# One-hots of the low destination bits stored by the prologue and loaded by the ranking; seven of 16 edge columns placed by products

## The edit

`sort_edges` keeps the one-hots of four blocks (`KEPT`) in spare room, and a new ACT program stores each block, 512 KB, to DRAM. The ranking no longer makes `lo_hot`: its SP queue loads it beside the two rows it already loads for each block. `PLACED` goes from 5 to 7, so that 150 instead of 108 of the 391 columns are placed by products and 241 instead of 283 are scattered.

```diff
@@ -256,7 +256,8 @@
 TAIL = E - (P - 1) * RC
 BLK = 16
 N_BLK = -(-RC // BLK)
-PLACED, LAST_PLACED, FROM = 5, 3, 3
+KEPT = 4
+PLACED, LAST_PLACED, FROM = 7, 3, 3
 
 
 def columns_of(blk):
@@ -289,6 +290,7 @@
         self.part_f, self.total = b.part_f, sb("total", [P, NT])
         self.chunk_f = sb("chunk_f", [NT, NCH])
         self.lo_dram = b.dram("lo_rows", [RC, P], BF16)
+        self.lo_hots = b.dram("lo_one_hots", [N_BLK, P, BLK * P], BF16)
         self.dst_dram = b.dram("dst_rows", [RC, P], U16)
 
     def open_places(self, b, spare):
@@ -314,10 +316,10 @@
         self.chunk_hot = b.met[:, :, :].rearrange("p c w -> p (c w)").bitcast(BF16).rearrange("p (s c) -> p s c", c=NCH)
 
 
-def lo_one_hots(e, b, r, blk):
+def lo_one_hots(e, b, r, blk, made):
 
     n, c0 = columns_of(blk), blk * BLK
-    return e.tensor_tensor(r.lo_hot[:, blk % 2, 0:n, :], b.iota_b[:, :].unsqueeze(1).to_broadcast([P, n, P]),
+    return e.tensor_tensor(made[:, blk % KEPT, 0:n, :], b.iota_b[:, :].unsqueeze(1).to_broadcast([P, n, P]),
                            r.lo_b[:, c0:c0 + n].unsqueeze(2).to_broadcast([P, n, P]), ALU.is_equal)
 
 
@@ -328,6 +330,7 @@
     dst_loaded, rest_loaded, dve, made, pool = b.shared("load_1", 16 * 3)[0], *(b.sem(n) for n in ("edge_loaded", "edge_dve", "edge_made", "edge_pool"))
     hot_made, hot_used, counted, placed, starts = (b.sem(n) for n in ("h_hot_made", "h_hot_used", "h_counted", "h_placed", "h_starts"))
     filled, rows_turned, rows_kept, turn_in = b.sem("tails_filled"), b.sem("rows_turned"), b.sem("rows_kept"), b.sem("turn_in")
+    hots_stored = [b.counted(f"load_{k + 2}", 16 * len(range(k, N_BLK, KEPT))) for k in range(KEPT)]
     with ExitStack() as own, nc.Block() as block:
         sb = lambda n, s, d=F32: b.sb(n, s, d, own)
         names = ("src", "dst", "edge_type_16", "edge_type_8", "edge_weight")
@@ -344,6 +347,7 @@
         start = room[:, 3 * at:4 * at].rearrange("p (j t) -> p j t", j=BLK)
         room = room[:, 4 * at:4 * at + 4 * RC].rearrange("p (a k c) -> p a k c", a=2, k=2)
         top, low = room[:, 0].bitcast(I32), room[:, 1]
+        made_hots = spare.rearrange("p a n -> p (a n)")[:, 8 * NT * BLK + 8 * RC:][:, 0:KEPT * BLK * P].rearrange("p (k c q) -> p k c q", k=KEPT, c=BLK)
         low_code, high_code = room[:, 1, 0].bitcast(I32), room[:, 1, 1].bitcast(I32)
         chunks_i, chunks = sb("chunks_i", [P, NT], I32), sb("chunks", [P, NT])
         first, base = sb("first_chunk", [P, NT + 1]), sb("base", [P, NT])
@@ -378,6 +382,16 @@
             e.wait_ge(b.s_x, 16 * 5)
             b.wait_stores(e)
             e.wait_ge(b.s_fill, 16)
+
+        @block.scalar
+        def _(e):
+            for blk in range(N_BLK):
+                n = columns_of(blk)
+                e.wait_ge(hot_made, blk + 2)
+                e.dma_start(r.lo_hots[blk][:, 0:n * P], made_hots[:, blk % KEPT, 0:n, :].rearrange("p c q -> p (c q)")
+                            ).then_inc(hots_stored[blk % KEPT].sem, 16)
+            for k, s in enumerate(hots_stored):
+                e.wait_ge(*s.at(16 * len(range(k, N_BLK, KEPT))))
 
         @block.gpsimd
         def _(e):
@@ -437,9 +451,10 @@
             e.tensor_tensor(r.hi[:, :, :], tile_b[:, :].unsqueeze(1).to_broadcast([P, RC, NT]),
                             hi_b[:, :].unsqueeze(2).to_broadcast([P, RC, NT]), ALU.is_equal).then_inc(hot_made, 1)
             for blk in range(N_BLK):
-                if blk >= 2:
-                    e.wait_ge(hot_used, blk - 1)
-                lo_one_hots(e, b, r, blk).then_inc(hot_made, 1)
+                if blk >= KEPT:
+                    e.wait_ge(hot_used, blk - KEPT + 1)
+                    e.wait_ge(*hots_stored[blk % KEPT].at(16 * (blk // KEPT)))
+                lo_one_hots(e, b, r, blk, made_hots).then_inc(hot_made, 1)
                 if blk == 3:
                     e.wait_ge(rows_turned, 1)
                     for bank, kept in ((0, lo_turned), (1, dst_turned)):
@@ -501,7 +516,7 @@
                 e.wait_ge(hot_made, blk + 2)
                 for k in range(columns_of(blk)):
                     c = blk * BLK + k
-                    last = e.matmul(ps[:, 4, k * NT:(k + 1) * NT], r.lo_hot[:, blk % 2, k, :], r.hi[:, c, :],
+                    last = e.matmul(ps[:, 4, k * NT:(k + 1) * NT], made_hots[:, blk % KEPT, k, :], r.hi[:, c, :],
                                     start=(c == 0), stop=True, skip_group_check=True)
                 last.then_inc(hot_used, 1)
             e.wait_ge(hot_used, N_BLK)
@@ -522,7 +537,7 @@
         self.b, self.r, self.order, self.between = b, r, order, between
         sem = lambda n: b.sem(f"rank_{n}")
         self.row_in = [sem("row_in0"), sem("row_in1")]
-        self.lo_t_made, self.lo_hot_made = sem("lo_t_made"), sem("lo_hot_made")
+        self.lo_t_made = sem("lo_t_made")
         self.high, self.low = b.shared("act_1", N_BLK)[0], b.shared("dve_1", N_BLK)[0]
         self.looked, self.moved = b.shared("pe_1", N_BLK)[0], b.shared("pe_2", N_BLK)[0]
         self.ranked, self.multiplied, self.chosen = b.shared("dve_4", N_BLK)[0], b.shared("dve_2", N_BLK)[0], b.shared("dve_3", N_BLK)[0]
@@ -551,9 +566,11 @@
             if blk >= 2:
                 e.wait_ge(self.ranked, blk - 1)
                 e.wait_ge(self.lo_t_made, blk - 1)
+                e.wait_ge(self.moved, blk - 1)
             for t, dram in ((r.lo_row, r.lo_dram), (r.dst_row, r.dst_dram)):
                 e.dma_start(t[:, blk % 2, 0:n, :].rearrange("p c q -> p (c q)"),
                             on_all(dram[c0:c0 + n, :].rearrange("c q -> (c q)"))).then_inc(self.row_in[blk % 2], 16)
+            e.dma_start(r.lo_hot[:, blk % 2, 0:n, :].rearrange("p c q -> p (c q)"), r.lo_hots[blk][:, 0:n * P]).then_inc(self.row_in[blk % 2], 16)
             if blk == 1:
                 self.order.sync(e)
             self.between.sync(e, blk)
@@ -605,7 +622,7 @@
         b, r = self.b, self.r
         for blk in range(N_BLK):
             e.wait_ge(self.lo_t_made, blk + 1)
-            e.wait_ge(self.lo_hot_made, blk + 1)
+            e.wait_ge(self.row_in[blk % 2], 48 * (blk // 2 + 1))
             if blk:
                 e.wait_ge(self.multiplied, blk)
             e.wait_ge(self.low, blk + 1)
@@ -679,11 +696,10 @@
         def one_hots(blk):
 
             n, h = columns_of(blk), blk % 2
-            e.wait_ge(self.row_in[h], 32 * (blk // 2 + 1))
+            e.wait_ge(self.row_in[h], 48 * (blk // 2 + 1))
             if blk >= 2:
                 e.wait_ge(self.moved, blk - 1)
             e.tensor_scalar(r.lo_t[:, h, 0:n, :], r.lo_row[:, h, 0:n, :], r.part_f[:, :], None, ALU.is_equal).then_inc(self.lo_t_made, 1)
-            lo_one_hots(e, b, r, blk).then_inc(self.lo_hot_made, 1)
 
         one_hots(0)
         for blk in range(N_BLK):
```

## What the kernel has to compute

```python
e = edge_emb[edge_type]
x_src, x_dst = node_embeddings[src], node_embeddings[dst]
messages = (x_src + e) @ msg_W + msg_b
att_in = jnp.concatenate([x_src, x_dst, e, task_rep], axis=-1)
edge_weight = 1.0 + edge_scale * jnp.tanh(_gelu(att_in @ att_W1 + att_b1) @ att_W2 + att_b2)
messages = (messages * (1.0 + 0.5 * jnp.tanh(msg_gamma)) + msg_beta) * edge_weight
agg = jax.ops.segment_sum(messages, dst, num_segments=n_nodes)
...
x = _layernorm(x + _L0_gnn_ref(x, edge_index, edge_type_16, ...), axis=-1)
```

## Baseline

| | |
|---|---|
| median of 3 executions | 3634.98 us (3631.04 to 3635.08) |
| profiled execution, its time | 3634.52 us |
| profiled execution, span | 3632.7 us |
| busy over the span | PE 79%, DVE 73%, POOL 60%, ACT 53% |
| last one-hots of the prologue made | about 75 us |
| scatters of records, first to last start | 101.5 to 509.9 us |
| last index row of the ranking (`rows`) made | 436.9 us |
| first step of the decode | 515.9 us |

### Its profile

How to read it: one execution, slowest core, us unless ns; L and a number is a source line. 1 busy time by engine, 2 the same in 40 slices (tenths; PEclk the granted TensorE clock), 3 DMA queues, 4 the chain that set the end, 5 groups by cost and what they waited for, 6 DMA issues and landing times. The chain is left out here.

```text
span 3632.7 us, 59741 instructions
## 1 busy us (share of the span) xinstructions
PE 2852.6 (79%) x14869; PEld 1755.7 (48%) x14869; DVE 2641.7 (73%) x7559; ACT 1922.9 (53%) x6218; POOL 2197.2 (60%) x2264
## 2 busy tenths in 40 slices
PE   2578619999989699577777768599999998888885
PEld 1444305555556455354555535466666654333332
DVE  9899828999987455688888854599999955444444
ACT  0277705555552154377777743378887844333333
POOL 0687767777767532566666523677776312777774
PEclk9988859999999699699999989799999998565665
DMA  4334337888870488877776734777777634333335
GB/s 133 115 86 124 109 96 242 265 261 265 265 202 25 116 333 341 283 219 208 213 204 203 187 106 175 213 220 220 220 221 218 157 125 185 103 103 103 103 104 102
DMA packets 259351, 651.50 MB, mean 179 GB/s; under 512 B 65353, under 2 KB 114324, under 8 KB 252244
## 3 DMA queue, kind: packets, MB, share of 16 engines
q0 software_dynamic: 143184, 474.54, 44.1%
q1 hardware_dynamic: 115844, 173.14, 14.9%
HBM read 505.48 MB, written 145.31 MB: 179 GB/s over the span
## 5 line engine op out<-in xcount | busy, mean ns | idle before, releaser
L1976 POOL DMA_INDIRECT a_rows<-table,met x568 | 549.7, 968 | 280.9 <-issue 120.0
L3537 PE MATMUL ps<-rows_in,hot_w 128*128 128x256 f32 x832 | 444.8, 644 | 104.5 <-ACT hot_w L3499 57.6
L1275 POOL DMA_INDIRECT rows_in<-table,met x416 | 411.5, 989 | 144.1 <-issue 107.1
L3487 POOL DMA_INDIRECT rows_in<-table,met x416 | 403.9, 971 | 140.6 <-issue 120.0
L3562 DVE TENSOR_TENSOR xs<-xs,ps 128x256 f32 x416 | 175.3, 421 | 303.9 <-PE ps L3537 302.1
L778 POOL DMA_INDIRECT records<-rec,rows x283 | 323.5, 1143 | 101.7 <-issue 86.0
L3537 PEld LDWEIGHTS ps<-rows_in,hot_w 128*128 128x128 f32 x832 | 196.0, 289 | 353.4 <-ACT hot_w L3499 176.9
L3499 ACT ACTIVATE hot_w<-hot,met 128x128 f32<-128x128 f32 x416 | 166.8, 402 | 374.8 <-PE ps L3537 345.6
L2452 PE MATMUL ps<-a_rows,a_hot 128*128 128x260 f32 x1136 | 314.3, 402 | 23.5 <-DVE acc L2458 16.1
L1976 POOL DMA_INDIRECT xs<-table,met x264 | 255.6, 968 | 122.9 <-issue 54.5
L2458 DVE TENSOR_TENSOR acc<-acc,ps 128x520 f32 x416 | 287.5, 691 | 20.5 <-issue 15.0
(11 more groups left out here) (473 smaller groups left out, 6422.9 us busy)
## 6 DMA issues: line engine op xcount, KB each, us to landing
a_hot_t<-one_hots SPq DMA_DIRECT2D x104, 256.0 KB, 4.8
table<-stage SPq DMA_DIRECT2D x25, 1024.0 KB, 3.9
rows_in<-table,met POOLq DMA_INDIRECT x832, 3.8
dst_row<-slot_rows SPq DMA_DIRECT2D x52, 256.0 KB, 5.2
one_hots<-hot_t SPq DMA_DIRECT2D x52, 256.0 KB, 3.6
by_dst<-lo_rows SPq DMA_DIRECT2D x24, 512.0 KB, 4.6
by_dst<-dst_rows SPq DMA_DIRECT2D x24, 512.0 KB, 5.7
a_rows<-table,met POOLq DMA_INDIRECT x568, 3.8
```

Of the source, the lines that this page charges most:

```text
L1275: e.indirect_dma_start(self.rows[:, n % self.RING, 0:2 * D], None, self.table, bass.IndirectOffsetOnAxis(ap=self.b.met[:, n, R_SRC:R_SRC + ...
L1976: e.indirect_dma_start(self.row(n, 0, self.width), None, self.table, bass.IndirectOffsetOnAxis(ap=b.met[:, n, self.word:self.word + 1], ax ...
L3487: e.indirect_dma_start(self.rows[:, n % self.RING, :], None, self.table, bass.IndirectOffsetOnAxis(ap=self.b.met[:, n, R_REL:R_REL + 1], a ...
L3537: e.matmul(b.ps[:, n % self.BANKS, 0:D], self.hot_w[:, n % GRP_H, :], self.rows[:, n % self.RING, :], start=True, stop=True).then_inc(self ...
```

## A guess before measuring

GpSimd's scatters bound the kernel before the decode; with 61 us off them, ScalarE's scalings would, ending near 465 us. The decode then starts near 468 instead of 516, so 3635 - 47 = 3588 us, range 3570 to 3608.

## Timing with the edit

Faster: a run takes 1.4% less time than it did.

The changed kernel takes 3582.27 us (median of 4 runs, 3580.26 to 3584.02) against 3635.03 us before on the same chip: a ratio of 0.9859, 95% interval 0.9845 to 0.9873, or 52.8 us less. The prediction was 3588 us (3570 to 3608).

The account below looks back on a forecast made before the run.

Parts of the forecast that it names:

- the scatters were the limit before: Ranking, kernel before: GpSimd's scatters run without a gap until 510 us, VectorE's indices done at 437, decode starting at 515.9.
- The 55 us of builds: Ranking: VectorE loses 24 builds of one-hots at 2.28 us each, 55 us.
- the new limit: Ranking: ScalarE's scalings, 74 us more against some 69 us idle before, become the limit and end near 465 us.
- idle 15 us: Ranking: about 15 us of ScalarE's idle time is left after the added scalings.
- VectorE's blocks fall to about 12.7 us: Ranking: VectorE's time for a block falls from 14.1 to about 12.7 us.
- The 18 us for its extra one-hots: Ranking: VectorE pays about 18 us for the extra one-hots of placed columns.
- GpSimd alone would be done near 430: Ranking: with 42 fewer scatters, 61 us less, GpSimd alone ends near 430 us and stops being the limit.
- little shorter: Ranking: GpSimd's scatters, some stretched while VectorE builds, should run a little shorter; no size given.
- the store of one-hots in the prologue is nearly free: Prologue: 12.8 MB more stores cost VectorE 3 to 6 us of waiting, mostly offset by the build saved before the first indices.
- 47 us at the decode: Start of decode: near 468 instead of 516 us, 47 us earlier.
- the rest follows unchanged: From the decode to the end: nothing else changes, so the time is 3635 - 47 = 3588 us.
- The strongest way to lose: Ranking: TensorE falls to its lower clock, blocks take 20 us, placing ends near 590, about 3705 us; slower: 0.03.

## Afterwards

### Why the prediction was right

**Right: the scatters were the limit before.** The prediction said that GpSimd's scatters of edge records, running without a gap until 510 us while VectorE was done with their indices at 437, set the start of the decode. With the stored one-hots alone the 283 scatters still ran back to back, each took 1.023 instead of 1.143 us, which is 34 us, and the decode came 33 us and the end 36 us earlier. The 55 us of builds that VectorE gave up did not count for themselves: its last indices were out only 7 us sooner, and GpSimd waited for indices only before its first scatter, as before.

**The main cause of the 52.8 us.** The chain of scatters became shorter: 42 columns fewer at 1.44 us each (61 us), and about 0.11 us less for each of the 241 that stay (26 us), because VectorE no longer builds one-hots beside them. Some 32 of these 87 us went again, since GpSimd now waited 47.7 us for indices instead of 15.8; its last scatter started 54.8 us earlier. With seven placed columns alone the kernel took 3589.0 us, 44.7 less; with the stored one-hots alone 3598.1 us, 35.6 less; with both 3582.3 us. The gains do not add, since the ranking itself becomes the limit: its last indices came at 447.6 us, later than before (436.9). The decode started at 463.1 instead of 515.9 us, 52.8 us earlier, and it now waited for the last placing product, 2 us behind ScalarE's last scaling, and no longer for the scatters. From there to the end the profiled executions took 3116.8 us before and 3117.7 after, so the whole gain lies ahead of the decode. (Over the profiled executions of all seven kernels this stretch varied from 3110.6 to 3117.7 us, so a few us of the total can come from there.)

**Right in size, incomplete in cause: the new limit.** The prediction named ScalarE's scalings as the new limit: 74 us more of them would go first into the 69 us that it had sat idle, down to 15 us of idle time, and they would end near 465. They ended at 461.0; from 148.0 to 461.0 ScalarE was busy some 298 of 313 us. But it was not alone. When it scaled only half as much, the time fell by 6 us and not by the 31 that I then expected, since a loop that the prediction did not see held the blocks where the tables run: ranks done, then three loads of 512 KB and behind them the two table stores on SyncE's queue, then the buffer free for ScalarE. It took about 15.8 us a block against ScalarE's 15.0. The trace of before shows it already: 31 of the 69 us that were taken for free room were waits for these stores, 2.6 us in a block of 14.3. The change itself then put a third load, 512 KB of one-hots, in front of them; with the stored one-hots alone the waits grew to 49 us and the block to 16.0. With the seven columns alone, without that load, ScalarE waited for no store. When the stores were issued first, the blocks took 15.0 us and the decode came 8 us earlier; with half of the scalings besides, the blocks fell to 12.6 us and the time to 3542.9 us. The prediction's idle 15 us held (14.6), 10 of them being these waits; that the sum came out so well although the loop was not in it is partly luck, as the loop and ScalarE's own work lay less than 1 us apart. That VectorE's blocks fall to about 12.7 us fits what was measured, but could be seen only with both obstacles out of the way. (The 18 us for its extra one-hots stood in no row; they took 16.9 us: 29.9 to 41.2 and 17.3 to 22.9 us.)

**Right, with a term that had no row: GpSimd alone would be done near 430.** 42 scatters fewer give 450; the other 20 us were the "little shorter" of the 241 that stay, for which the prediction showed nothing. It was 26 us in the change, and with both obstacles out of the way the last scatter ended at 422.7 us.

**Right: the store of one-hots in the prologue is nearly free.** 3 to 6 us of waiting were expected while the DMA engines were full of loads; it was 2.8 us. The first scatter started 2.3 us later than before, at 103.8 us (0.8 to 3.1 us later in the five kernels that store the one-hots), so the build saved there did not quite make up for it: the ranking's first block waited 7.1 us for its one-hots to come back, where it had waited 5.8 us for its rows.

**Mis-sized, with opposite signs: 47 us at the decode, "and the rest follows unchanged".** The decode moved by 52.8 us, 6 more than said, mainly since ScalarE ended 4 us sooner than thought; TensorE followed it by 2 us and added no more. And the rest did not follow unchanged at first: the first one-hots of layer 0 moved by only 46.1 us (534.2 to 488.1). The queue shows why; SyncE in the changed kernel:

```profile
459.84 0.37 SPq L1208 DMA_DIRECT2D by_dst<-dst_parts  x1
470.82 0.34 SPq L1254 DMA_DIRECT2D slot_rows<-slot_rows_sb  x1
471.42 1.14 SPq L1254 DMA_DIRECT2D type_rows<-type_rows_sb  x1
482.83 0.34 SPq L1310 DMA_DIRECT2D dst_row<-slot_rows  x1
```

The first line is a load of 4.8 MB, issued 12 us after the last indices. It needed 20.9 us, and the small stores that layer 0 waits for were issued into it; from their issue to the next load took 12.0 us. Before, that load went out at 444.0, long done when the stores came at 523.6, and the same step took 5.0 us. VectorE then waited 9.6 us for `type_row` where it waited 2.9 before, 10.8 with the seven columns alone, and 3.5 with the stored one-hots alone, where 44 us lie between that load and the decode. No run was made for this loss, but the others fit it: with half of the scalings the load had landed before the stores went out, and they took 4.8 us; with the table stores first it landed 5 us after their issue, and they took 7.1. Later the same code of layers 1 and 2 ran a few us shorter (layer 3's first gather moved by 53.6 us, and the span of the profiled executions by 51.9); what gave those back stays open.

**The strongest way to lose did not happen.** It was TensorE at its lower clock under more products, with blocks of 20 us and a time near 3705 us. The granted clock in mid-ranking (250 to 350 us) was 1.00 instead of 0.86, and the blocks took 15.8 us.

### What to carry to other kernels

When a chain of issues on one engine is the limit and another engine only feeds it, an operation taken off the feeder pays by what it did to the chain's own pace (here 0.12 us a scatter), not by its length; look for issues that become longer beside it. Before a gain is summed up, work out the next limit in each stage, and count loops through a DMA queue among them: buffer free, copy, work, wait, loads, store, landed. A transfer whose data is long ready should not be issued behind a later wait and behind larger loads, and adding a load ahead of it can use up what another engine gained. And before an engine's idle time is counted as room for more work, look at what ended each wait: here nearly half of it was the loop.

### What the runs showed of the hardware that was not expected

**VectorE's builds lengthened GpSimd's scatters.** One build, in the kernel before, ran from 305.24 to 307.52 us. GpSimd's timeline around it:

```profile
303.33 1.03 POOL L778 DMA_INDIRECT records<-rec,rows  x1 [0.30 <-issue]
304.66 1.48 POOL L778 DMA_INDIRECT records<-rec,rows  x1 [0.30 <-issue]
306.45 1.90 POOL L778 DMA_INDIRECT records<-rec,rows  x1 [0.30 <-issue]
308.65 0.96 POOL L778 DMA_INDIRECT records<-rec,rows  x1 [0.30 <-issue]
```

The undisturbed scatter takes 0.96 us, the two that overlap the build 1.48 and 1.90, 1.46 us more together. Taking 24 such builds (`tensor_tensor`) out shortened 283 scatters by 34 us in all, 1.4 us a build. With seven placed columns, the builds made the same difference: 1.159 us a scatter with them, 1.034 without. This was nearly the whole gain of storing the one-hots alone (35.6 us). The Trainium skill, on the page SBUF — State Buffer, section Who interferes with whom, says that a VectorE instruction with two SBUF inputs contends with a GpSimd instruction that reads SBUF, and infers that the generation of descriptors is not stalled by `tensor_tensor`. The run with the builds taken out (1.143 to 1.023 us) agrees with the first, if the scatter, whose row numbers lie in SBUF, counts as such a reader, and speaks against leaning on the second. Which part of a scatter waits, the traces do not show.

**Stores queue behind loads.** The second table store, 384 KB, landed 8.1 us after its issue (median) behind three loads of 512 KB and the first store, 6.9 us behind two loads and the first store in the kernel before, and 2.9 us when the two stores were issued ahead of the loads. The Trainium skill, on the page DMA: Bandwidth & Descriptors, section Queues, rings and completion order, says that descriptors are taken in ring order on each DMA engine; these three times agree. ScalarE's wait went away by both halves of that edit, the earlier issue (7 us) and the faster landing (5 us), and no run separates them.

**With two more placed columns a block, TensorE's clock stayed up.** In 250 to 350 us the granted clock was 0.86 before and 0.81 with the stored one-hots alone, a mix of the levels of 1.2 and 2.4 GHz; with seven placed columns, with or without stored one-hots, it stayed at 1.00. TensorE before, and then with seven placed columns alone:

```profile
265.85 0.57 PE L613 MATMUL ps<-turn,by_dst 128*128 128x50 bf16 x16 [2.36 <-DVE turn L693]
266.26 0.55 PE L617 MATMUL ps<-hi_hot,lo_hot 128*128 128x25 bf16 x16
266.67 5.38 PE L1118 MATMUL ps<-att,x_t 128*128 128x512 f32 x8
```

```profile
274.18 0.57 PE L613 MATMUL ps<-turn,by_dst 128*128 128x50 bf16 x16 [0.22 <-DVE turn L693]
274.59 0.55 PE L617 MATMUL ps<-hi_hot,lo_hot 128*128 128x25 bf16 x16
275.00 3.68 PE L1118 MATMUL ps<-att,x_t 128*128 128x512 f32 x8
```

Before, TensorE sat idle 2.4 us in one piece in such a block, and the eight table products behind that took 5.38 us; with seven columns its waits were short, mostly 0.5 us and for ScalarE's scalings, none above 1.2 us between 215 and 400 us, and they took 3.68. More products alone are not the condition: with half of the scalings it did as many products, but sat idle for up to 3.0 us in one piece, and the clock was 0.91. A table product took 0.759 us on average before and 0.602 after. 252 more placing products cost 44.7 us of TensorE's busy time (133.5 to 178.2 us), and the 100 table products gave 14.4 us back (60.4 to 46.0).
